# Projection, residual and second feed-forward layer with pixels on the partitions

## What was changed

`x1`, the projection's result, the output layer's result and the output all have pixels on the partitions. The projection and the output layer take the data (`u_sb`, `hq`) as the stationary operand, in tiles of 128 pixels, and the 96 columns of the weights as the moving one. The projection's bias comes through a 97th row of ones in `u_sb` and `att_sb`. The transposes of `x1` and ScalarE's copy of them are gone; the input for the residual comes as `x_res` in pixel order. The second bias of the network is a row along the free axis, added by `tensor_tensor`. In the opening ScalarE normalises unit 0 in GpSimd's stead, and five of SyncE's weight moves are issued by GpSimd (3) and ScalarE (2).

```diff
-        xc = sb("xc", [C, CB, PX])
+        xc = sb("xc", [128, CB, NQ, C])
-        x1_pix = sb("x1_pix", [128, NQ, C])
-        x1 = sb("x1", [C, 2, PX])
+        x1 = sb("x1", [128, 2, NQ, C])
-        f16 = sb("f16", [C, PX], FP16)
-        fb16 = sb("fb16", [C, PX], FP16)
+        f16 = sb("f16", [128, NQ, C], FP16)
+        fb16 = sb("fb16", [128, NQ, C], FP16)
...
 # SyncE, opening
             for dst in (conv_a, conv_b):
                 sp.dma_start(dst[0:C, :, :], fold_hi[0:C, :, :]).then_inc(s_upper, 16)
-            for dy in range(3):
-                sp.dma_start(conv_r[3 * E + dy:3 * E + dy + 1, :], fold_hi[C:KA, dy, :]).then_inc(s_w, 16)
             sp.wait_ge(s_lo, 3)
-            sp.dma_start(conv_b[C:128, :, :], fold_lo[0:E, :, :]).then_inc(s_w, 16)
-            sp.dma_start(conv_a[C:128, :, :], fold_lo[E:2 * E, :, :]).then_inc(s_w, 16)
...
 # ScalarE, opening: behind fold_hi
+            after_set(act, "lnnb", 0)
+            for j in range(NQ):
+                nc.scalar.activation(xn[0][:, j, :], xp[:, 0, j, :], ACT.Identity, bias=ln_nb[:, 0, j:j + 1],
+                                     scale=ln_r[:, 0, j:j + 1]).then_inc(done["xn1"], 1)
 # ScalarE, slot of unit 0
+                    act.dma_start(conv_b[C:128, :, :], fold_lo[0:E, :, :]).then_inc(s_bias, 16)
+                    act.dma_start(conv_a[C:128, :, :], fold_lo[E:2 * E, :, :]).then_inc(s_bias, 16)
 # GpSimd, opening
+            for i, dst in enumerate((u_sb, att_sb)):
+                nc.gpsimd.memset(dst[C:KA, :], 1.0).then_inc(s_ones, 1)
+                pool.wait_ge(s_ones, i + 1)
+            pool.wait_ge(s_hi, 3)
+            for dy in range(3):
+                pool.dma_start(conv_r[3 * E + dy:3 * E + dy + 1, :], fold_hi[C:KA, dy, :]).then_inc(s_top, 16)
...
 # ScalarE, loop
-            def attended_pixels(m, bank=conv_ps[2]):
-
-                after(act, "xT2", m)
-                nc.scalar.activation(x1_pix_of(m).rearrange("p j c -> p (j c)"), bank[:, 0:NQ * C],
-                                     ACT.Copy).then_inc(done["xs2"], 1)
-                nc.scalar.activation(f16[:, :], bank[0:C, :], ACT.Copy).then_inc(done["f16"], 1)
+                nc.scalar.activation(f16[:, :, :], by_tile(bank), ACT.Copy).then_inc(done["f16"], 1)
 # VectorE, loop
-                nc.vector.scalar_tensor_tensor(x1_of(m), bank[0:C, :], proj_bias,
-                                               xc[:, m % CB, :], ALU.add, ALU.add).then_inc(done["x1"], 1)
+                nc.vector.tensor_tensor(x1_of(m), by_tile(bank), xc[:, m % CB, :, :],
+                                        ALU.add).then_inc(done["x1"], 1)
-                nc.vector.tensor_scalar(fb16[:, :], f16[:, :], b2_f[:, 0:1], None, ALU.add)\
-                  .then_inc(done["fb16"], 1)
+                nc.vector.tensor_tensor(fb16[:, :, :], f16[:, :, :],
+                                        b2_f[:, :].unsqueeze(1).to_broadcast([128, NQ, C]),
+                                        ALU.add).then_inc(done["fb16"], 1)
-                after(dve, "xs2", m)
-                batch_sums(2, lambda j: x1_pix_of(m)[:, j, :])
+                after(dve, "x1", m)
+                batch_sums(2, lambda j: x1_of(m)[:, j, :])
 # TensorE, loop
-                mm(conv_ps[2][0:C, :].rearrange("p (i h n) -> p i h n", h=2, n=NP), projT,
-                   u_sb[:, :].rearrange("p (h i n) -> p i h n", h=2, n=NP),
-                   start=True, stop=True).then_inc(done["yps"], 1)
+                for j in range(NQ):
+                    last = mm(conv_ps[2][:, j * C:(j + 1) * C], u_sb[:, j * 128:(j + 1) * 128], projT,
+                              start=True, stop=True)
+                last.then_inc(done["yps"], 1)
-            def turn_attended(m, bank=conv_ps[2]):
-
-                after(pe, "x1", m)
-                to_pixels(bank, x1_of(m)).then_inc(done["xT2"], 1)
             def output_layer(g, bank):
 
                 after(pe, "hq", g)
-                for j in range(MT):
-                    last = mm(bank[0:C, :], w2T[:, j * C:(j + 1) * C], hq[:, j, :],
-                              start=(j == 0), stop=(j == MT - 1))
+                for i in range(NQ):
+                    for j in range(MT):
+                        last = mm(bank[:, i * C:(i + 1) * C], hq[:, j, i * 128:(i + 1) * 128],
+                                  w2T[:, j * C:(j + 1) * C], start=(j == 0), stop=(j == MT - 1))
                 last.then_inc(done["fps"], 1)
```

More of the change, by code:

```diff
@@ L24, in qkv_row_order, with metaformer_block_kernel @@
     return [i for r in rows for i in r]
-def metaformer_block_kernel(nc, x_chan, x_pix, conv_rows, dw_taps, matrices, rel_table, out):
-    N, C = x_chan.shape[0], x_chan.shape[1]
+def metaformer_block_kernel(nc, x_res, x_pix, conv_rows, dw_taps, matrices, rel_table, out):
+    N, C = x_pix.shape[0], x_pix.shape[3]
     HEADS = rel_table.shape[0]
@@ L41, in metaformer_block_kernel @@
     KR = 3 * E + 6
-    MT = (matrices.shape[1] - 128 - NW // 2 * PC - 7 - NP - 2 * C) // (1 + 128 + C)
+    MT = (matrices.shape[1] - 128 - NW // 2 * PC - 5 - NP - 3 * C) // (1 + 128 + C)
     HID = MT * 128
@@ L70, in metaformer_block_kernel @@
         edge_rows = part(128, NP)[3 * E:KR, :]
[L71 to L72 removed]
+        temp_col, b2_rows, b1_col = part(C, 1), part(128, C), part(128, MT)
+        projT, proj_nextT, w1_f = part(KA, C), part(KA, C), part(C, HID)
         w2_f = part(128, MT * C)
@@ L96, in metaformer_block_kernel @@
         w2T = sb("w2T", [128, MT * C], FP8)
-        b1_q, b2_q = sb("b1_q", [128, MT], FP8), sb("b2_q", [C, 1], FP8)
-        b1_f, b2_f = sb("b1_f", [128, MT]), sb("b2_f", [C, 1])
+        b1_q, b2_q = sb("b1_q", [128, MT], FP8), sb("b2_q", [128, C], FP8)
+        b1_f, b2_f = sb("b1_f", [128, MT]), sb("b2_f", [128, C], FP16)
         rel_rows = sb("rel_rows", [128, HEADS, WS * SIDE])
@@ L140, in metaformer_block_kernel @@
         vn_late = sb("vn_late", [128, NW // 2, C])
-        att_sb = sb("att_sb", [C, PX])
+        att_sb = sb("att_sb", [KA, PX])
         g_ch = sb("g_ch", [C, NW, PC])
@@ L172, in metaformer_block_kernel @@
         s_shift, s_rel16 = sem("s_shift"), sem("s_rel16")
-        s_middle = sem("s_middle")
+        s_middle, s_top = sem("s_middle"), sem("s_top")
+        s_ones = sem("s_ones")
         s_xc = [sem(f"s_xc{i}") for i in range(CB)]
@@ L221, in metaformer_block_kernel @@
         UPPER_MOVES = 2
-        MOVES = 8
-        BIAS_MOVES = 3
+        MOVES = 3
+        BIAS_MOVES = 5
+        TOP_MOVES = 3
         THIRDS = 5
@@ L248, in both_heads, with by_tile @@
             return pair[0:C, 0:2, :].rearrange("p h (i a n) -> p (h i) a n", a=2, n=NP)
+        def by_tile(bank):
+            return bank[:, 0:NQ * C].rearrange("p (j c) -> p j c", c=C)
         def by_half(ap):
@@ L378, in normalise @@
                 for j in range(NQ):
-                    nc.scalar.activation(xn[1][:, j, :], x1_pix_of(g)[:, j, :], ACT.Identity, bias=ln_nb[:, 1, j:j + 1],
+                    nc.scalar.activation(xn[1][:, j, :], x1_of(g)[:, j, :], ACT.Identity, bias=ln_nb[:, 1, j:j + 1],
                                          scale=ln_r[:, 1, j:j + 1], saturate=False).then_inc(done["xn2"], 1)
@@ L425, in weighted_v @@
                 after(act, "ups", m)
-                nc.scalar.activation(per_window(u_sb), both_heads(pair)[:, :, 0, :], ACT.Copy, scale=row_parity[:, 0:1])\
+                nc.scalar.activation(per_window(u_sb[0:C, :]), both_heads(pair)[:, :, 0, :], ACT.Copy, scale=row_parity[:, 0:1])\
                    .then_inc(done["u0"], 1)
@@ L452, in attended @@
                 for half, bank in enumerate(banks):
-                    nc.scalar.activation(att_sb[:, half * PX // 2:(half + 1) * PX // 2], bank[0:C, 0:PX // 2], ACT.Copy)\
+                    nc.scalar.activation(att_sb[0:C, half * PX // 2:(half + 1) * PX // 2], bank[0:C, 0:PX // 2], ACT.Copy)\
                       .then_inc(done["att_sb"], 1)
@@ L918, in second_heads @@
                 after(dve, "u0", m)
-                nc.vector.scalar_tensor_tensor(per_window(u_sb), both_heads(pair)[:, :, 1, :], row_parity[:, 1:2],
-                                               per_window(u_sb), ALU.mult, ALU.add).then_inc(done["u1"], 1)
+                nc.vector.scalar_tensor_tensor(per_window(u_sb[0:C, :]), both_heads(pair)[:, :, 1, :], row_parity[:, 1:2],
+                                               per_window(u_sb[0:C, :]), ALU.mult, ALU.add).then_inc(done["u1"], 1)
             def network_bias(g):
@@ L1092, in add_residual @@
                     pool.wait_ge(s_o[g % OB], 16 * (g // OB))
-                nc.gpsimd.tensor_tensor(o_sb[:, g % OB, :], x1_of(g), fb16[:, :], ALU.add)\
+                nc.gpsimd.tensor_tensor(o_sb[:, g % OB, :, :], x1_of(g), fb16[:, :, :], ALU.add)\
                   .then_inc(done["out"], 1)
+            for i, dst in enumerate((u_sb, att_sb)):
[4 more added lines that the diff above has]
```

(57 more changed lines are left out.)

35 lines of the change are left out of this document (11 added, 24 removed).

## The computation

```python
# x: (1, 96, 512, 512) fp32; windows of 8x8 pixels, 6 heads of 16 channels
n1  = layernorm over channels (x)
qkv = depthwise3x3(qkv_w @ n1 + qkv_b) + dw_b         # per window, 288 channels
q, k = l2-normalised over the 64 pixels of a window
a_ch = softmax(q k^T * temperature)                   # 16x16 per head
a_sp = softmax(q^T k + relative position bias)        # 64x64 per head
out  = (a_ch v) a_sp
x1   = x + proj_w @ out + proj_b
# q_mul: 8-bit float (5 exponent, 2 mantissa bits); q_acc: 16-bit float (5, 10)
t = layernorm over channels (x1)
h = relu(q_acc(q_acc(q_mul(t) q_mul(W1)^T) + q_mul(b1)))   # 384 hidden
y = x1 + q_acc(q_acc(q_mul(h) q_mul(W2)^T) + q_mul(b2))
```

## The kernel as it stood

| what | value |
|---|---|
| median of 3 runs | 1142.63 us (1141.38 to 1176.61) |
| profiled execution's own time | 1141.44 us |
| span of its slowest core | 1139.9 us (cores: 1133.2 to 1139.9) |
| TensorE busy | 1070.7 us, 94% |
| VectorE busy | 920.2 us, 81% |
| ScalarE busy | 838.5 us, 74% |
| GpSimd busy | 424.3 us, 37% |
| DMA | 80.34 MB, mean 70 GB/s |
| chain that ended last | TensorE 87%, issue 4%, ScalarE 3%, VectorE 3% |

### Profiler output for the unedited kernel

The page is one execution under the profiler, slowest core; times in us unless marked ns, Lnnn a source line. Parts: engine busy times, 40 slices in busy tenths (PEclk is TensorE's granted clock), DMA queues, the critical chain, the costliest instruction groups (busy, mean ns, idle before and its releaser), DMA issues.

```text
span 1139.9 us, 58634 instructions; the slowest of 8 cores (1133.2 to 1139.9 us)
## 1 busy us (share of the span) xinstructions
PE 1070.7 (94%) x22168; PEld 688.0 (60%) x22168; DVE 920.2 (81%) x3022; ACT 838.5 (74%) x1690; POOL 424.3 (37%) x521
## 2 busy tenths in 40 slices
PE   1798999999999999999999999999999999999975
PEld 0465666666666666666666666666666666666652
DVE  5377888888888888888888888888888888888783
ACT  2356877777787777777777777777777787777766
POOL 2132443434343433434334343443434344343331
PEclk9999999999999999999999999999999999999975
DMA  6132322332333233233223323323322332232210
GB/s 150 46 72 61 79 62 72 79 79 58 78 79 71 63 78 71 64 77 78 58 77 78 71 64 77 71 66 77 80 69 67 76 79 63 72 72 62 57 38 29
DMA packets 127160, 80.34 MB, mean 70 GB/s; under 512 B 87265, under 2 KB 110017, under 8 KB 126785
## 3 DMA queue, kind: packets, MB, share of 16 engines
q1 hardware_dynamic: 125746, 75.63, 27.4%
q10 hardware_dynamic: 1136, 0.96, 0.4%
HBM read 27.29 MB, written 12.58 MB: 35 GB/s over the span
## 4 chain that ended last, share of the span: by engine, by line
PE 87%; issue 4%; ACT 3%; DVE 3%; SPq 1%; DMA 1%; POOL 0%; DVEq 0%; POOLq 0%; ACTq 0%
PE conv_ps L1141 18%; PE conv_ps L1142 17%; PE conv_ps L1144 6%; PE conv_ps L1165 6%; PE wide_ps L1187 5%; PE wide_ps L1216 5%; PE conv_ps L1300 4%; PE turn_ps L1172 4%; PE wide_ps L1204 3%; PE wide_ps L1285 3%; PE wide_ps L1340 3%; PE turn_ps L1243 2%; PE conv_ps L1178 2%; PE conv_ps L1172 2%; PE conv_ps L1273 2%
## 5 line engine op out<-in xcount | busy, mean ns | idle before, releaser
L1141 PE MATMUL conv_ps<-xa,conv_a 128*128 128x448 f16 (+2 forms) x1152 | 398.5, 346 | 1.9 <-DVE xb L681 1.0
L1142 PE MATMUL conv_ps<-xb,conv_b 128*128 128x448 f16 (+2 forms) x1152 | 397.5, 345 | 0.0
L1084 POOL TENSOR_TENSOR p_sp<-p_sp,rel_exp 128x512 f32<-128x512 f32 x192 | 239.2, 1273 | 252.7 <-ACT p_sp L420 252.7
L1073 POOL TENSOR_SCALAR xn<-xp,ln_r,ln_nb 128x96 f32<-128x96 f32 x256 | 107.6, 435 | 323.3 <-DVE ln_nb L675 323.3
L1141 PEld LDWEIGHTS conv_ps<-xa,conv_a 128*128 128x128 f16 x1152 | 112.2, 97 | 92.0 <-issue 3.5
L1142 PEld LDWEIGHTS conv_ps<-xb,conv_b 128*128 128x128 f16 x1152 | 112.7, 98 | 85.8 <-issue 0.5
L1093 POOL TENSOR_TENSOR o_sb<-x,fb 96x512 f32<-96x512 f32 x62 | 71.6, 1155 | 129.9 <-DVE fb L926 129.9
L860 DVE TENSOR_REDUCE z_sp<-p_sp 128x24 f32<-128x1536 f32 x63 | 109.6, 1740 | 2.6 <-POOL p_sp L1084 2.5
L482 ACT ACTIVATE hq<-hb 128x1536 fp8e5<-128x1536 f16 x63 | 93.4, 1483 | 16.6 <-DVE hb L854 16.6
L420 ACT ACTIVATE p_sp<-wide_ps 128x512 f32<-128x512 f32 x192 | 99.6, 592 | 3.6 <-PE wide_ps L1187 3.6
L1144 PE MATMUL conv_ps<-xr,conv_r 102*128 102x448 f16 (+1 forms) x384 | 97.3, 361 | 0.0
(11 more groups left out here) (156 smaller groups left out, 2152.9 us busy)
## 6 DMA issues: line engine op xcount, KB each, us to landing
xp<-x_pix SPq DMA_DIRECT2D x64, 192.0 KB, 3.7
kx<-kn SPq DMA_DIRECT2D x384, 32.0 KB, 2.1
xc<-x_chan SPq DMA_DIRECT2D x64, 192.0 KB, 2.8
out<-o_sb SPq DMA_DIRECT2D x64, 192.0 KB, 3.0
v_sb<-qv_sb SPq DMA_DIRECT2D x64, 64.0 KB
v_sb<-v_sb SPq DMA_DIRECT2D x256, 16.0 KB
v_sb<-kv_sb SPq DMA_DIRECT2D x64, 64.0 KB
xr<-xa SPq DMA_DIRECT2D x128, 28.0 KB, 1.9
```

The lines of the kernel that those rows point to most:

```text
L1073: nc.gpsimd.tensor_scalar(xn[0][:, j, :], xp[:, u % XB, j, :], ln_r[:, 0, j:j + 1], ln_nb[:, 0, j:j + 1], ALU.mult, ALU.add).then_inc(done ...
L1084: nc.gpsimd.tensor_tensor(weights, weights, table.unsqueeze(1).to_broadcast([128, NW // 2, 2 * NP]), ALU.mult).then_inc(done["pb"], 1)
L1141: mm(dst, conv_a[:, dy + 1, cols(dx)], shifted(xa), start=(k == 0), stop=False)
L1142: mm(dst, conv_b[:, dy + 1, cols(dx)], shifted(xb), start=False, stop=False)
```

## A guess before measuring

The prediction took TensorE's own sequence to bound the kernel. From 1142.6 us it took 43 us over 61 units (0.71 us each), added 3 for waits and took 3.5 for opening and ending: 1099 us, 1084 to 1120 us 8 times in 10.

## Measured

New time over old: 0.9833, so faster.

The changed kernel takes 1123.7 us (median of 4 runs, 1120.62 to 1125.24) where the kernel before takes 1142.84: a ratio of 0.9833, 95% interval 0.9806 to 0.9861. It is faster by 19 us where some 44 were forecast. A run in which the cores of one die were granted a lower clock than the others (the 1176.61 us of the kernel before is one) counts in no ratio of this document.

What follows compares the result with a forecast made beforehand.

Steps and rivals of the forecast that it cites:

- TensorE sets the time where the change acts: Whole loop: TensorE, busy 94% of the span, bounds the kernel; only changes to its own sequence count, 61 times over.
- a slack of about a tenth: VectorE in the loop: spare time of about a tenth, so only 3 us taken back for waits that surface.
- The transposes of `x1` that go are worth 0.53 us a unit: TensorE in the loop: removing the transposes of the sum saves 31.6 us busy and 1.0 us idle over 62 units.
- The projection gets 0.15 us cheaper: TensorE in the loop: eight short records at 98 ns, about 0.8 us plus drain, replace two taking 1.02 us a unit.
- The output layer is even, with a gain of 0.03 us: TensorE in the loop: twelve 96-column matmuls at 58 ns, about 0.7 us plus drain, replace three taking 0.81 us.
- VectorE's operations: VectorE in the loop: residual add gets 384 columns for 512, but the second bias loses its fast scalar form.
- The opening gives 2.5 us, the ending 1: Outside the loop: five issues of about 0.55 us leave SyncE's queue, 2.5 us; the ending loses a transpose and copy, 1 us.
- The way to the other side: Projection and output layer: unhidden weight loads add 2.1 us a unit against 0.53 saved, near 1230 us; slower given 0.03.

## Review

### Why the prediction was right in direction and wrong in size

The forecast was 1099 us, 1084 to 1120, with faster by over 2% as the likely case. Measured were 1123.7 us, above that range and 1.7% faster. The direction and the place of the gain, TensorE's sequence in the loop, were right; the size was over twice too large, and the step that failed is that TensorE would go on setting the time.

**The main cause.** The change takes 0.47 to 0.50 us of TensorE's own work out of each of some 60 slots, about 29 us, and the loop got only 15.5 us shorter (59 slots, mean 16.616 to 16.354 us on the slowest cores). A slot is the stretch from one unit's projection to the next unit's. The typical slot of the changed kernel is 16.24 us where TensorE alone would take 15.91; before, it was 16.49 where TensorE took 16.38. So the limit is no longer TensorE's work. The run that shows it: with another 0.34 us a slot of the output layer left out of the changed kernel, the typical slot stayed at 16.24 us and the kernel at 0.984 of the time before; the 0.34 us turned into waiting for ScalarE ahead of the 8-bit transposes of the normalised tokens (3.3 us of such waits became 20.0).

**What holds the slot.** ScalarE and VectorE hand the work to and fro, and the trace can be read as a ring: ScalarE copies the hidden sums, VectorE adds their bias, ScalarE turns them to 8 bits and squares k, VectorE makes the norms and, further down its list, the shifted channel scores, ScalarE takes the exponentials of both softmaxes, and only then may TensorE write the next hidden layer. VectorE waited 51.3 us for the pixel copy of `x1` before; that wait went with the copy, and 47.0 us came back as waiting for the hidden sums. These engines are 72% and 82% busy, and their slack is idle time at hand-overs that none of the orders tried filled. Which ring binds is shown only in part, and no run took work from ScalarE, which would test it. With VectorE's work cut by 1.4 us a slot, the slot fell from 16.24 to 16.13 us; with the transposes later as well it was still 16.13 to 16.19, and the kernel at 0.982. Several ways of 16.1 to 16.2 us lie side by side, one of them through TensorE's product of `v` with the channel weights. In the lists of waits of the loop none was ended by a transfer. Not one of the four altered versions that kept TensorE's work (transposes and hidden layer later; transposes later and the scores shifted earlier; VectorE's sums cut; sums cut and transposes later) came near 15.91 as its typical slot; that all the difference to it would be won by shortening them was not shown.

**A second loss.** Some slots are over 17 us long, and there TensorE stops between two matmuls of one line, where no semaphore stands. Worked out from the records of all 8 cores over 950 us of the loop: steps of over 0.5 us from one start to the next came to 1.9 us a core before, 4.6 after, and 7 to 11 in the reordered and cut versions of the changed kernel. In each of the 17 stops before and the 38 after, the matmul that ended it started 1.2 to 1.7 us after the end of a packet on the queue for instructions, of which one comes about every 6 us; a tenth of the loop's time lies that far behind a packet, and all 55 stops did. We take it that TensorE waited for its own instructions; no run tested it in another way. This took some 3 us of the gain, and more of every attempt to go faster.

**Step by step.**

- *TensorE sets the time where the change acts.* Right for the kernel before, by a margin of 0.1 us a slot only: cutting VectorE's work there won 4 us. The prediction read 94% busy and next to no idle time as a limit that would stay; it looked for the second limit in VectorE's busy share ("a slack of about a tenth") and took 3 us for it, where about 14 came. This is the step that failed most. An average busy share says nothing on a ring of hand-overs. A hint was in the trace of before: VectorE idle for 51.3 us in 56 waits of 0.9 us, once a slot, always for the same copy, so that a good part of its slack lay at one hand-over.
- *The transposes of `x1` that go are worth 0.53 us a unit.* From start to start they took 0.37. The busy time of a group runs to the end of its last matmul, about 0.16 us into the next group. This over-sized the sum by 10 us.
- *The projection gets 0.15 us cheaper.* It stayed: 0.953 to 0.959 us. The price of 98 ns was taken from transposes of the same shape, and the 1.02 us of before were busy time where 0.953 from start to start was the measure. Ordinary fp32 records with a 97x128 stationary tile took 120 ns each on the mean, 108 ns between starts inside the group; with every tile loaded twice, for half the columns each, it was 113 and 107 ns and the kernel took 46 us more. So the columns do not set the pitch, and the load of the tile explains it. Another 9 us. The Trainium skill, "TensorE: Matmul & The Clock Gate", section "LDWEIGHTS (loading the stationary operand)", puts a load at its columns over 1.2 in ns, whatever the rows; for 128 columns that is 107 ns, and the trace agrees with 107 to 108 ns from start to start.
- *The output layer is even, with a gain of 0.03 us.* It gained 0.14 us a slot: 12 matmuls at 50 ns. This under-sized the sum by 6 us. The Trainium skill, "TensorE: Matmul & The Clock Gate", section "Weight-path perf modes — Fast Weight Load (FWL) and DoubleRow", has a faster load for stationary tiles of a full 128 columns that are not fp32. The trace agrees: the 8-bit loads of 128 columns took 98 ns on the mean where those of 96 columns had taken 123.
- *VectorE's operations.* The residual add, on 384 columns for 512, fell from 738 to 544 ns; the second bias took 358 ns for 349 in its new form. With the rest, VectorE's busy time fell by 5.0 us; it got lighter, as forecast, and the waits came all the same.
- *The opening gives 2.5 us, the ending 1.* The second projection starts 2.7 us earlier, and from the 61st to the end it takes 2.7 us less.
- *The way to the other side*, short matmuls whose loads are not hidden, at 0.15 us each in the output layer and 0.25 us in the projection, did not come: they took 0.05 and 0.12. (12 times 0.15 and 8 times 0.25 less the 0.81 and 1.02 us of before would have added 1.97 us a unit, not 2.1; the 1230 us belong to 1.97.)

The sum as measured: about 22 us for the transposes, 8 for the output layer, 0 for the projection, 14 given back as waits and stops, 5 at both ends, so 21 us of span.

### What to carry to other kernels

Before pricing a cut of the busiest engine's work, look at what the other engines wait for once a slot. If two of them hand work to and fro all around the slot, their ring has a length of its own, and the gain stops there. Price a group of matmuls from its start to the next group's start, from rows of the same kind of operation with the same stationary tile, not from its busy time. And test a supposed limit by taking away more of it: here a further cut of TensorE's work that left the slot as it was told more than the reorderings did.

### What the runs showed of the hardware

- A VectorE operation with two SBUF inputs stood behind a running GpSimd operation that reads SBUF: `ln_var`, on 8 elements a partition, took 0.15 us at the least, 0.34 in the median of the changed kernel and 1.25 in the median once another order on VectorE put its start just behind the start of a 1.27 us multiply; it ended within 0.03 us of that multiply. The Trainium skill, "SBUF — State Buffer", section "Who interferes with whom", says that such a pair contends, as VectorE's second input comes through the read interface that it shares with GpSimd, and calls the shared ports an exclusive lock; the trace agrees, with 1.25 us for 0.34.
- TensorE seems to run short of instructions with some 350 matmuls and as many loads in 16 us: it stopped for 0.5 us and more without a semaphore and went on 1.2 to 1.7 us after an instruction packet had ended, 55 times of 55. It came to 1.9 us a core before the change, 4.6 after, 10.8 with two groups placed later, and 10.8 with two thirds of the output layer left out.
- fp32 matmul records with 48 moving columns had the pitch of those with 96 (107 and 108 ns between starts, with a 97x128 stationary tile), while 8-bit ones with 96 columns and a 128x128 stationary tile ran at 50 ns.
